# Order of SyncE's transfers and place of a small transpose in an attention layer with a quantised linear layer

## The chip, the cores and the metric

One Trainium2 chip (trn2), one of its cores. The metric is the device time of one execution in microseconds (us). A core has five engines that run side by side and wait for each other through semaphores: TensorE (PE; its weight loads are PEld), VectorE (DVE), ScalarE (ACT), GpSimd (POOL) and SyncE (SP), which here issues every DMA transfer. "SPq" in a row is SyncE's issue of a transfer, not the transfer itself.

## What is computed

One transformer layer in float32 on x of shape (2, 512, 512), 1,024 tokens in two batches: causal attention with 32 heads of 16, residual and layer norm, then a linear layer whose input is quantised per token to 8 bits and whose weights are 8 bits, residual and layer norm.

```python
q, k, v = (x @ W.T + b for each of Wq, Wk, Wv)          # (2, 32, 512, 16) each
scores = where(causal, q @ k.T / sqrt(16), -inf)
x = layernorm(x + (softmax(scores) @ v) @ Wo.T + bo)
x_scale = max(amax(abs(x), -1), 1e-8) / 127
x_q = clip(round(x / x_scale), -128, 127)
x = layernorm(x + (x_q @ weight_q.T) * x_scale * weight_scale + bias)
```

## The kernel before

The kernel first projects q and k (each split into parts whose products add up to full precision) and v. Then comes the attention loop: 16 blocks (NG = 16) of two heads in both batches. Every engine has its own program with its own `step(k, r, M)`, where k is the step and r = k mod 4; `rounds` runs four steps a pass of a hardware loop. Steps 1 to 3 and the last ones are written out ahead of and behind the loop.

The softmax is done with the scores in both orders. In step k TensorE works through six units (0 to 5) of a block, and in each unit:

- `scores` (L412, and the causal mask added by L420): scores of block k with queries on the partitions. VectorE's `maxima` (L736) takes the negated maximum of each query from them.
- `values` (L453): product of the probabilities of block k - 3 with v, in four of the six units.
- `scores_t` (L437): transposed scores of block k - 2, with the query's negated maximum added inside the product: three extra rows of `qr` hold it in three parts. ScalarE's exponential (L588) turns them into probabilities, and GpSimd (L981) zeroes what is masked on the diagonal.

The maxima of block k - 1 take this way in step k: GpSimd's `split_max` makes three bf16 parts of them (L960 to L966), TensorE's `max_rows` (L463) turns them into rows by a transpose, ScalarE copies the rows to SBUF (`negrows`, L601), and SyncE's `set_rows` (L260) moves them into the ring tile `qr` of that block, where `scores_t` needs them in unit 0 of step k + 1. The parameter `m` says where in a step the turn stands: on TensorE behind unit m, on ScalarE behind the first m exponentials. Before, TensorE's m is 2 (behind the third unit) and ScalarE's is 3; step NG has its own values, 1 and 2, in both kernels.

In step 1 TensorE also has the last block of the value projection (L372) to do, ahead of unit 2, and VectorE adds its bias (L724) before it goes on with the maxima.

SyncE issues in order, and each helper waits first: `stage` (L250, L252: q and k of the next block into the ring tiles, four transfers of 192 KB, once a step of `scores_t` is done), `move_out` (L268: the output of block k - 4, once ScalarE has copied it out of PSUM into `pv_sb`), in every fourth step (r = 3) `move_sums` (L274: the sums of exponentials of four blocks), and `set_rows`. In the last four steps it also loads the output weights (L327), sends the reciprocals of the sums to memory (`send`, L281) and reads them back spread over the heads (`spread`, L289). VectorE makes the reciprocals (L741), multiplies the outputs with them (`scaled`, L749) and, for the last two blocks, copies the outputs out of PSUM itself (L794).

Of the kernel before, what the change touches and what calls it, by code (L numbers as in the profile page):

```python
# [49 lines left out]
NG = H // GH  # L50
# [25 lines left out]
def build(nc, xT, x, WqT, bq, WkT, bk, WvT, bv, WoT, bo, WfT, ws, fb, out):  # L76
    recips = nc.dram_tensor("recips", (KC, B, P // HD, L), F32, kind="Internal").ap()
    with ExitStack() as ctx:
# [133 lines left out]
        def wait_pos(eng, s, v):  # L212

            if not isinstance(v, int) or v > 0:
                eng.wait_ge(s, v)
# [9 lines left out]
        def rounds(eng, first, last, body):  # L225

            with eng.Fori(first, last) as M:
                for r in range(4):
                    body(4 * M + r, r, M)
# [3 lines left out]
        def _(sp):  # L233
# [11 lines left out]
            def stage(n, r, m):  # L245

                wait_pos(sp, t_ready, UNITS * (n - 3))
                for hh in range(GH):
                    mine, to = slice(r + 4 * hh, P, P // HD), HALF * hh
                    sp.dma_start(qr[r][to:to + RB, :].bitcast(F32),  # L250
                                 slots_q[mine, m, :, :].bitcast(F32)).then_inc(staged[r], 16)
                    sp.dma_start(kr[r][to:to + RB, :].bitcast(F32),  # L252
                                 slots_k[mine, m, :, :].bitcast(F32)).then_inc(staged[r], 16)

            def set_rows(n, r):

                sp.wait_ge(mt_copied, n + 1)
                for hh in range(GH):
                    of = slice(hh * RM * B * KC, (hh + 1) * RM * B * KC)
                    sp.dma_start(qr[r][HALF * hh + RB:HALF * hh + RB + RM, :].bitcast(F32),  # L260
                                 negrows[of, :].bitcast(F32)).then_inc(rows_set[r], 16)

            def move_out(n, r, m):

                sp.wait_ge(pv_copied, n + 1)
                for b in range(B):
                    p = 2 * GH * HD * b + HD
                    sp.dma_start(outsum[32 * r:32 * r + 32, m, 0, b * L:(b + 1) * L],  # L268
                                 pv_sb[p:p + GH * HD, r, :]).then_inc(out_moved[r], 16)

            def move_sums(m):

                for hh, p in ((0, 0), (1, 3 * HD)):
                    sp.dma_start(sums[64 * hh:64 * hh + 64, m, :], pv_sb[p:P:64, :, :]).then_inc(sums_moved, 16)  # L274

            def send(m0, m1):

                sp.wait_ge(recip_done, m1)
                for m in range(m0, m1):
                    for hh in range(GH):  # L280
                        sp.dma_start(recips[m].rearrange("b (r hh) q -> hh (b r) q", hh=GH)[hh],  # L281
                                     sums[64 * hh:64 * hh + 64, m, :]).then_inc(recips_out, 16)

            def spread(m0, m1):

                sp.wait_ge(recips_out, 32 * m1)
                for m in range(m0, m1):
                    for b in range(B):
                        sp.dma_start(outsum[:, m, 1, b * L:(b + 1) * L],  # L289
                                     recips[m, b].unsqueeze(1).broadcast_to([P // HD, HD, L])).then_inc(recips_in[m][b], 16)  # L290
# [17 lines left out]

            def step(k, r, M):
                stage(k + 1, (r + 1) % 4, M + (1 if r == 3 else 0))  # L310
                move_out(k - 4, r, M - 1)
                if r == 3:
                    move_sums(M - 1)
                set_rows(k - 1, (r + 3) % 4)
            rounds(sp, 1, NG // 4 - 1, step)

            for r in range(4):
                k = NG - 4 + r
                if r < 3:
                    stage(k + 1, r + 1, KC - 1)  # L320
                move_out(k - 4, r, KC - 2)
                if r == 3:
                    move_sums(KC - 2)
                set_rows(k - 1, (r + 3) % 4)
                if r == 0:
                    for kk in range(KC):
                        sp.dma_start(wo_raw[kk][:, :], WoT[kk * P:(kk + 1) * P, :]).then_inc(wo_loaded, 16)  # L327
                if r == 1:
                    send(0, 2)
                if r == 2:  # L330
                    spread(0, 2)
            move_out(NG - 4, 0, KC - 1)
            send(2, 3)
            set_rows(NG - 1, 3)
            spread(2, 3)

            sp.wait_ge(staged[3], 64 * KC)
# [21 lines left out]
        def _(pe):  # L359
# [30 lines left out]
            def project_v(t):  # L390

                if t < 2:
                    pe.wait_ge(parts_done, 15 + t)
                else:
                    pe.wait_ge(v_done, 5 if t == 2 else 7)
                for k in range(KC):
                    project(5, k, t, banks[V_BANK[t]])


            def scores(k, r, u, peeled):  # L400

                i, bs, width = unit(u)
                if u == 0:
                    pe.wait_ge(staged[r], 16 * (k - r) + 64)
                if peeled:
                    wait_pos(pe, max_done, UNITS * k + u - 2)
                wait_pos(pe, exp_done, UNITS * (k - 2) + u - 1)
                dst = slot[(2 * u) % 3]
                for n, b in enumerate(bs):
                    for hh in range(GH):  # L410
                        rows_of = slice(HALF * hh, HALF * hh + RB)
                        nc.tensor.matmul(dst[:, hh, n * width:(n + 1) * width],  # L412
                                         qr[r][rows_of, b * L + i * P:b * L + (i + 1) * P],
                                         kr[r][rows_of, b * L:b * L + width], start=True, stop=False,
                                         skip_group_check=True)
                    for c in range(2):
                        for hh in range(GH):
                            half = slice(HALF * hh, HALF * (hh + 1))
                            at_col = (n + 1) * width - P + HALF * c
                            mm = nc.tensor.matmul(dst[:, hh, at_col:at_col + HALF], picks[half, c, :], mask[half, c, :],  # L420
                                                  start=False, stop=(c == 1), skip_group_check=True)
                mm.then_inc(s_ready, 1)
# [35 lines left out]
            def max_rows(n, r2):  # L458

                if isinstance(n, int) and n == 0:  # L460
                    pe.wait_ge(v_done, 6)
                wait_apart(pe, (negsplit, n + 1), (mt_copied, n))
                nc.tensor.transpose(mt[0:RM * S4 * KC, 0:P], negparts[r2][:, :, :, :].rearrange("p h r x -> p (h r x)"),  # L463
                                    ident[:, :]).then_inc(mt_ready, 1)

            def step(k, r, M, peeled=False, s=True, t=True, v=True, m=2, between={}):

                for u in range(UNITS):
                    if u in between:
                        project_v(between[u])  # L470
                    if s:
                        scores(k, r, u, peeled)
                    if v and u in PV_BETWEEN:
                        values(k - 3, (r + 1) % 2, PV_BETWEEN[u])
                    if t:
                        scores_t(k - 2, (r + 2) % 4, u, UNITS * k + u if s else UNITS * NG, not s)
                    if u == m:
                        max_rows(k - 1, (r + 1) % 2)
# [72 lines left out]
        def _(act):  # L551
# [35 lines left out]
                a = slot[(2 * u + 1) % 3][:, :, 0:len(bs) * width]  # L587
                nc.scalar.activation(o, a, ACT.Exp, scale=HD ** -0.5).then_inc(exp_done, 1)  # L588

            def step(k, r, M, t=True, v=True, m=3):  # L590

                if t:
                    wait_pos(act, pv_ready, k - 3)
                    for u in range(m):
                        exps(k - 2, r % 2, u)
                if m:

                    act.wait_ge(mt_ready, k)

                    wait_pos(act, rows_set[(r + 2) % 4], 8 * (k - r) + (32 if r >= 2 else 0))  # L600
                    nc.scalar.copy(negrows[:, :], mt[0:RM * S4 * KC, 0:P]).then_inc(mt_copied, 1)  # L601
                if t:
                    for u in range(m, UNITS):
                        exps(k - 2, r % 2, u)
                if v:
                    q = (r + 1) % 4
                    act.wait_ge(pv_ready, k - 2)
                    act.wait_ge(out_moved[q], 8 * (k - 3 - q) + 16)
                    act.wait_ge(sums_moved, 8 * (k - 3 - q) + 16)
                    nc.scalar.copy(pv_sb[:, q, :], pv[:, :]).then_inc(pv_copied, 1)  # L610
# [457 lines left out]
```

## Time and profile before

| | |
|---|---|
| device time, median of 3 runs | 285.66 us (284.66 to 286.17) |
| device time of the profiled execution | 285.66 us |
| span of the profiled execution, first to last instruction | 283.8 us |
| busy share of the span | PE 87%, DVE 65%, ACT 56%, POOL 38% |
| chain of work that ended last, by engine | PE 65%, DVE 13%, DMA 7%, ACT 6%, SPq 4%, issue 3%, POOL 1% |
| mean granted TensorE clock | 0.899 of full speed |

The span leaves out what lies ahead of the first and behind the last instruction, 1.9 us here. The chain of work that ended last is followed back from the last instruction: at each step to what released it, or to the instruction before it on its engine. Times in the rows below are counted from the start of the span.

### The profile page before, as it was taken

The numbers are of one execution on the slowest core, as the hardware profiler recorded it, in microseconds if no ns is written. First come the engines' busy times: TensorE is split into PE (matmuls) and PEld (weight loads), VectorE is DVE, ScalarE is ACT, GpSimd is POOL, SyncE is SP. The second block draws the span as 40 slices with busy tenths as digits, with TensorE's granted clock in tenths as the row PEclk, the third lists the DMA queues.
The fourth block names the chain that finished last, engine by engine and source line by source line (L and its number), as shares of the span: only waits on it lengthen the run. The fifth ranks groups of instructions, "written<-read, shape, count | busy, mean of one in ns | idle before, by whom it ended". The sixth has DMA issues, their size and how long they took to land.

```text
span 283.8 us, 5738 instructions
## 1 busy us (share of the span) xinstructions
PE 246.3 (87%) x1998; PEld 150.6 (53%) x2000; DVE 185.8 (65%) x285; ACT 157.8 (56%) x238; POOL 106.7 (38%) x194
## 2 busy tenths in 40 slices
PE   1999999999979999998999989899789977397661
PEld 1788888877756444544444444444332755274220
DVE  3465724325787678777677778667956318989983
ACT  5456844300016476776666767647759503667752
POOL 5000000300132354544345444425543490759961
PEclk9999999999985699999999999979957997689655
DMA  6765002490023555566765667873238440001222
GB/s 182 225 217 155 0 0 64 97 174 0 0 59 62 113 110 110 109 108 113 131 128 116 115 116 170 178 134 128 70 106 263 146 136 17 1 0 38 76 99 87
DMA packets 15746, 29.47 MB, mean 104 GB/s; under 512 B 3696, under 2 KB 4976, under 8 KB 15728
## 3 DMA queue, kind: packets, MB, share of 16 engines
q1 hardware_dynamic: 15728, 29.24, 43.6%
q8 instruction: 10, 0.16, 0.3%
q14 instruction: 8, 0.07, 0.1%
HBM read 11.80 MB, written 2.23 MB: 49 GB/s over the span
## 4 chain that ended last, share of the span: by engine, by line
PE 65%; DVE 13%; DMA 7%; ACT 6%; SPq 4%; issue 3%; POOL 1%; DVEq 0%; POOLq 0%
PE slot L372 16%; PE pv L453 15%; PE slot L437 10%; PE slot L412 9%; PE pv L372 5%; ACT probs L588 3%; PE mt L372 3%; DMA kr<-slots_k 2%; PE slot L420 2%; DVE negmax L736 2%; DVE z L874 2%; PE slot L520 2%; DMA outsum<-recips 2%; DVE x L829 1%; DVE z L812 1%
## 5 line engine op out<-in xcount | busy, mean ns | idle before, releaser
L736 DVE TENSOR_REDUCE negmax<-slot 128x2 f32<-128x1024 f32 (+2 forms) x96 | 97.5, 1045 | 31.5 <-PE slot L420 31.5
L588 ACT ACTIVATE probs<-slot 128x1024 f32<-128x1024 f32 (+1 forms) x96 | 84.3, 883 | 44.9 <-PE slot L437 44.6
L981 POOL TENSOR_SCALAR_AFFINE_SELECT probs<-probs 128x512 f32<-128x512 f32 x64 | 41.1, 644 | 71.5 <-ACT probs L588 71.5
L453 PE MATMUL pv<-probs,v_ring 128*32 128x128 f32 (+3 forms) x512 | 51.8, 483 | 1.5 <-ACT pv_sb L610 1.0
L437 PE MATMUL slot<-qr,kr 51*128 51x512 f32 (+3 forms) x256 | 48.4, 420 | 3.8 <-DVE negmax L736 2.5
L412 PE MATMUL slot<-kr,qr 48*128 48x512 f32 (+3 forms) x256 | 47.2, 390 | 2.9 <-DMA kr<-slots_k 1.5
L437 PEld LDWEIGHTS slot<-qr,kr 51*128 51x128 f32 x256 | 23.6, 202 | 39.9 <-DVE negmax L736 20.7
L412 PEld LDWEIGHTS slot<-kr,qr 48*128 48x128 f32 x256 | 25.7, 196 | 11.7 <-ACT probs L588 8.1
L420 PE MATMUL slot<-mask,picks 64*128 64x64 bf16 x512 | 31.1, 202 | 0.0
L372 PE MATMUL slot<-x_hi,w_hi 128*128 128x512 f32 x48 | 20.1, 418 | 5.8 <-DVE x_lo L697 5.8
L420 PEld LDWEIGHTS slot<-mask,picks 64*128 64x128 bf16 x512 | 15.8, 100 | 13.5 <-issue 7.3
L372 PE MATMUL slot<-x_hi,w_lo 128*128 128x512 f32 x48 | 19.7, 411 | 0.0
L372 PE MATMUL slot<-x_lo,w_hi 128*128 128x512 f32 x48 | 19.7, 410 | 0.0
L601 ACT CAST negrows<-mt 48x128 fp32r<-48x128 bf16 x16 | 3.9, 247 | 26.9 <-PE mt L463 26.9
L950 POOL MEMSET kr<- 128x1024 f32 x1 | 1.0, 954 | 47.6 <-PE mt L372 47.6
L500 PE MATMUL slot<-wo_hi,attn_r 128*128 128x512 f32 x40 | 14.7, 451 | 3.6 <-DVE attn_r L756 3.6
L520 PE MATMUL slot<-wf,xqT 128*128 128x512 bf16 x30 | 11.8, 534 | 5.1 <-ACT xqT L662 4.8
L453 PEld LDWEIGHTS pv<-probs,v_ring 128*32 128x32 f32 x512 | 11.2, 112 | 7.9 <-issue 3.6
L1016 POOL TENSOR_SCALAR qa<-qa 128x512 f32<-128x512 f32 x7 | 10.6, 1509 | 12.7 <-ACT qa L654 12.7
L372 PEld LDWEIGHTS slot<-x_hi,w_hi 128*128 128x128 f32 x48 | 9.7, 202 | 7.9 <-DVE x_lo L697 5.8
L697 DVE TENSOR_TENSOR w_lo<-raw,w_hi 128x512 fp32r<-128x512 f32 x12 | 7.9, 690 | 8.9 <-ACT w_hi L556 8.9
L960 POOL CAST negparts<-negmax 128x16 bf16<-128x16 f32 x16 | 3.6, 225 | 23.8 <-DVE negmax L736 23.8
(131 smaller groups left out, 376.3 us busy)
## 6 DMA issues: line engine op xcount, KB each, us to landing
qr<-slots_q SPq DMA_DIRECT2D x32, 192.0 KB, 4.2
kr<-slots_k SPq DMA_DIRECT2D x32, 192.0 KB, 4.5
raw<-in_xT SPq DMA_DIRECT2D x8, 256.0 KB, 3.9
outsum<-pv_sb SPq DMA_DIRECT2D x32, 64.0 KB, 3.9
outsum<-recips SPq DMA_DIRECT2D x8, 256.0 KB
xb<-in_x SPq DMA_DIRECT2D x1, 2048.0 KB, 10.1
out<-res SPq DMA_DIRECT2D x8, 256.0 KB, 2.0
raw<-in_WqT SPq DMA_DIRECT2D x4, 256.0 KB, 3.5
```

The costliest lines, as they stand in the source:

```text
L372: mm = nc.tensor.matmul(dst, lhsT, rhs, start=(k == 0 and n == 0), stop=(k == KC - 1 and n == 2))
L412: nc.tensor.matmul(dst[:, hh, n * width:(n + 1) * width], qr[r][rows_of, b * L + i * P:b * L + (i + 1) * P], kr[r][rows_of, b * L:b * L + ...
L420: mm = nc.tensor.matmul(dst[:, hh, at_col:at_col + HALF], picks[half, c, :], mask[half, c, :], start=False, stop=(c == 1), skip_group_chec ...
L437: mm = nc.tensor.matmul(dst[:, hh, c * width:(c + 1) * width], kr[r][rows_of, b * L + j * P:b * L + (j + 1) * P], qr[r][rows_of, b * L + j ...
L453: mm = nc.tensor.matmul(pv[32 * q:32 * q + 32, j * P:L], v_ring[r2][:, b * KC + j, 32 * hh:32 * hh + 32], probs[r2][:, off + s * w:off + ( ...
L500: mm = nc.tensor.matmul(rows[t % 5], attn_r[:, m, a, c], w[:, m, :], start=(m == 0 and n == 0), stop=(m == KC - 1 and n == 2))
L520: mm = nc.tensor.matmul(y2[t % 2], xqT[t % 2][:, k, :], wf[:, k, :], start=(k == 0), stop=(k == KC - 1))
L588: nc.scalar.activation(o, a, ACT.Exp, scale=HD ** -0.5).then_inc(exp_done, 1)
L697: nc.vector.tensor_tensor(to[:, k, :], raw[c % 4][:, :], h[:, k, :].bitcast(F32), ALU.subtract).then_inc(split_done, 1)
L736: nc.vector.tensor_reduce(o, a, AX.X, ALU.max, negate=True).then_inc(max_done, 1)
L981: nc.gpsimd.affine_select(out=v, in_=v, compare_op=ALU.is_ge, fill=0.0, base=0, pattern=[[0, S4], [1, P]], channel_multiplier=-1).then_inc ...
L1016: nc.gpsimd.tensor_scalar(qa[t % 2][:, :], qa[t % 2][:, :], MAGIC - 128.0, None, ALU.max).then_inc(clip_done, 1)
```

## The change

SyncE's `set_rows` stands directly behind `stage` in a step, ahead of `move_out` and `move_sums`, in the loop and in the four steps behind it; after them `set_rows(NG - 1, 3)` stands ahead of `move_out` and `send`. TensorE's default m becomes 1 and ScalarE's 2, so that the transpose stands behind a step's second unit, and the copy behind its second exponential. This holds for the steps that are written out too, step 1 among them.

```diff
             def step(k, r, M):
                 stage(k + 1, (r + 1) % 4, M + (1 if r == 3 else 0))
+                set_rows(k - 1, (r + 3) % 4)
                 move_out(k - 4, r, M - 1)
                 if r == 3:
                     move_sums(M - 1)
-                set_rows(k - 1, (r + 3) % 4)
             rounds(sp, 1, NG // 4 - 1, step)
...
                     stage(k + 1, r + 1, KC - 1)
+                set_rows(k - 1, (r + 3) % 4)
                 move_out(k - 4, r, KC - 2)
                 if r == 3:
                     move_sums(KC - 2)
-                set_rows(k - 1, (r + 3) % 4)
...
+            set_rows(NG - 1, 3)
             move_out(NG - 4, 0, KC - 1)
             send(2, 3)
-            set_rows(NG - 1, 3)
             spread(2, 3)
...
-            def step(k, r, M, peeled=False, s=True, t=True, v=True, m=2, between={}):
+            def step(k, r, M, peeled=False, s=True, t=True, v=True, m=1, between={}):
...
-            def step(k, r, M, t=True, v=True, m=3):
+            def step(k, r, M, t=True, v=True, m=2):
```

## Rows read from the trace of the kernel before

**Rows 1.** Chain of work that ended last, value products in unit 5 (start us, us, what)

```profile
132.28 0.78 PE pv L453 x8
...
141.62 0.78 PE pv L453 x8
...
157.56 0.78 PE pv L453 x8
...
174.06 0.78 PE pv L453 x8
```

**Rows 2.** The chain behind step 11, where rows of maxima land

```profile
165.45 2.18 DMA qr<-negrows
...
167.75 0.50 PE slot L437 x2
```

**Rows 3.** Timeline of SyncE in step 7, r = 3 (start us, us, queue, line, transfer)

```profile
129.29 1.31 SPq L268 DMA_DIRECT2D outsum<-pv_sb  x2
130.73 1.36 SPq L274 DMA_DIRECT2D sums<-pv_sb  x2
132.21 1.56 SPq L260 DMA_DIRECT2D qr<-negrows  x2
```

**Rows 4.** Timeline of a regular step (5) and the start of the next, all engines

```profile
111.78 0.50 PE L437 MATMUL slot<-qr,kr 51*128 51x512 f32 x2
111.85 0.22 POOL L966 TENSOR_TENSOR negparts<-negrest,negparts 128x16 bf16<-128x16 f32 x1
...
113.03 0.44 PE L437 MATMUL slot<-qr,kr 51*128 51x384 f32 x2
...
113.40 0.24 PE L463 MATMUL mt<-ident,negparts 128*48 128x128 bf16 x1
...
114.22 0.24 ACT L601 CAST negrows<-mt 48x128 fp32r<-48x128 bf16 x1
...
114.55 1.59 SPq L260 DMA_DIRECT2D qr<-negrows  x2
...
114.86 1.86 ACT L588 ACTIVATE probs<-slot 128x768 f32<-128x768 f32 x2 [0.40 <-PE slot L437]
...
117.69 0.49 PE L437 MATMUL slot<-qr,kr 51*128 51x512 f32 x2
```

**Rows 5.** Timeline of step 1 and the start of step 2

```profile
76.36 0.50 PE L372 MATMUL pv<-w_hi,x_hi 128*128 128x512 f32 x1
...
77.34 0.22 POOL L966 TENSOR_TENSOR negparts<-negrest,negparts 128x16 bf16<-128x16 f32 x1
...
79.43 0.69 DVE L724 TENSOR_TENSOR v_all<-pv,bv_all 128x512 f32<-128x512 f32 x1 [0.74 <-PE pv L372]
...
83.73 0.79 PE L437 MATMUL slot<-qr,kr 51*128 51x512 f32 x2 [1.16 <-DVE negmax L736]
```

**Rows 6.** Timeline of SyncE, step 12 and from step 16 on

```profile
173.87 1.84 SPq L327 DMA_DIRECT2D wo_raw<-in_WoT  x4
...
206.43 1.59 SPq L260 DMA_DIRECT2D qr<-negrows  x2
...
213.85 0.58 SPq L342 DMA_DIRECT2D xb<-in_x  x1
```

**Rows 7.** Timeline of TensorE, start of step 14 and unit 1 of step 16

```profile
184.67 0.50 PE L412 MATMUL slot<-kr,qr 48*128 48x512 f32 x2 [1.48 <-DMA kr<-slots_k]
...
205.87 0.24 PE L463 MATMUL mt<-ident,negparts 128*48 128x128 bf16 x1 [1.15 <-POOL negparts L966]
```

**Rows 8.** Timeline of VectorE, step 17

```profile
218.54 0.69 DVE L794 COPY pv_sb<-pv 128x512 f32<-128x512 f32 x1 [1.75 <-PE pv L453]
```

**Rows 9.** Page, transfers by line (KB each, median us from issue to landing)

```profile
xb<-in_x SPq DMA_DIRECT2D x1, 2048.0 KB, 10.1
```

**Rows 10.** The chain behind the loop, last sums' reciprocals

```profile
226.60 1.86 DMA recips<-sums
...
229.19 4.74 DMA outsum<-recips
```

## The prediction

> **What bounds the kernel now.** I read the page first (busy shares, then the chain of work that ended last), then the chain in order of time, then one regular step of the attention loop over all engines, then SyncE's issues step by step, then the start and the end of the loop, where the change works differently from its middle.
>
> The reader is to see three things. The chain runs mostly through TensorE, and in the loop it repeats: the value product of a step's last unit comes back 15.94 us after two steps, so a regular step takes 7.97 us [rows 1]. Two steps are longer. From 132.28 to 141.62 one step took 9.34, 1.37 too long; from 157.56 to 174.06 two steps took 16.50, 0.56 too long [rows 1]. Both are steps behind a fourth step of the round (r = 3), in which SyncE also issues the sums: there it goes outputs, sums, rows of maxima, one behind the other [rows 3], and TensorE's first transposed-score product of the next step starts when the rows land: issued at 165.45, landed 2.18 later at 167.63, product at 167.75 [rows 2].
>
> In a regular step the same rows are only just in time. In the step shown ScalarE has copied them at 114.46, SyncE issues from 114.55 (two issues in 1.59, so the second at about 115.35), and 2.18 later is 117.53; the product that needs them starts at 117.69 [rows 2, 4]. With the 0.12 that the late case shows between landing and product, nothing is left over. But the regular step is not set by the rows: the chain there is TensorE and ScalarE's exponentials, and the rows never stand in it. Rows that land earlier are worth something only where they were late.
>
> **The change part by part.**
>
> *Order on SyncE.* In a regular step the rows wait for ScalarE's copy, not for the outputs (copy done 114.46, issue 114.55 [rows 4]), so the order alone changes nothing there. In a fourth step the outputs start at 129.29, the sums at 130.73, and the rows at 132.21 [rows 3]. Without these 2.9 us ahead they would go as soon as the copy is done: 114.46 and two regular steps is 130.40 [rows 1, 4], so about 1.8 us earlier, more than the step was late. So both late steps lose their stall: minus 1.37 and minus 0.56. The outputs go some 2 us later, behind both row issues; their slot is used again four steps (32 us) later, which hides it. In a fourth step SyncE now ends with the sums, by my count 0.3 us into the next step; the staging that follows is needed a step later, and it costs nothing unless the staging has less room than that.
>
> *The turn in the middle steps.* TensorE's transpose moves from behind the third unit's product (113.03; it starts 0.37 later at 113.40) to behind the second's (111.78), so it could start at 112.15 [rows 4]. It needs GpSimd's last split, which ends at 112.07 [rows 4]; with a signal of 0.05 to 0.12 that is 112.12 to 112.19. The two meet: no wait, or some hundredths. Queued behind the transpose are the next unit's scores, and behind them the exponentials that close the loop, so any wait here is paid in every step. Lower bound 0, upper bound 0.1 in each of 12 loop steps, 1.2; nearest the rows is 0 to 0.04, and I take 0.3 in all. The third unit's exponential moves back by the transpose's cost, some 0.2 to 0.35; ScalarE sits idle 0.40 before the next one [rows 4], which hides it. The copy comes about 1 us earlier, so the rows get that much slack.
>
> *The turn in the second step, before the loop.* Here the cover is missing. After the second unit TensorE goes on at 76.36 with the last block of the value projection, while GpSimd's first split ends only at 77.56; the transpose stands at its old place behind that projection [rows 5]. Moved up, it waits until about 77.62, takes 0.17, and the projection starts at about 77.78 instead of 76.36: plus 1.42. Behind the projection wait VectorE's addition of the bias (79.43, released by it) and then five maxima in one run, and the third step's first product waits for these maxima (83.73, after 1.16 of idle [rows 5]). No cover stands between, so all 1.42 go through. In the third step the transpose moves from a busy place to one where TensorE waited for ScalarE: minus 0.2. Bounds: 0.9 if more of this is taken up, 2.2 if the longer idle time also lowers TensorE's clock.
>
> *Behind the 12th step.* The output weights (1 MB) are issued at 173.87 [rows 6], and the next staging lands behind them; TensorE waits 1.48 for it [rows 7]. That landing is set by SyncE and the transfers, which the change moves by only about 0.2 (rows go 1 us earlier there, the outputs take their place ahead of the weights). So of the 0.56 gained one step earlier only some 0.2 survive; the rest becomes a longer wait for the staging. Bounds 0 and 0.6.
>
> *The end.* In the last steps SyncE now puts the last rows ahead of outputs and reciprocals. The rows start at 206.43, when they are copied, as before [rows 6]. Behind them: outputs 1.3, the reciprocals' two issues 1.4. From the second of these, at 210.1, landing takes 1.86, and from the second spread issue, at 212.7, 4.74 [rows 10]: the spread is there at 217.4 instead of about 213. VectorE multiplies with it (0.65, till 218.05) before it copies the last block but one out of PSUM, at 218.54, a copy that the last value products wait for [rows 8]. Half a microsecond of cover is left: price 0, up to 0.6 if the spread is slower. The load of x, at 213.85 [rows 6], goes out at about 215.7 and lands 10.1 later [rows 9], at 225.8, about 1.9 later and across the last sums, whose transfer the end waits for: 0 to 1. On the other side the third group's sums are later, so VectorE's reciprocals and products move away from GpSimd's last split, for which TensorE waited 1.15 [rows 7]; of that the spread lets at most 0.9 through. I take plus 0.2, bounds minus 0.9 and plus 1.0.
>
> A rule of the Trainium skill speaks for that last gain (SBUF — State Buffer, section on the two separate sides of SBUF): VectorE with two operands in SBUF and GpSimd hold one port pair in turn, and the other blocks. GpSimd's wait here fits it; by the rule alone, without the late spread, the sum would be 1.1 lower.
>
> *Sum.* Against the profiled execution's own 285.66 us (283.8 of span and 1.9 around it), which is also the median of the three runs: minus 1.37, minus 0.2, plus 1.42, minus 0.2, plus 0.3, plus 0.2 = plus 0.15. Forecast 285.8 us: no change. Half a per cent, 1.43 us, is about what a measurement of this kernel can tell from no change.
>
> **The rivals.**
>
> *A, faster: the late steps' gain is kept whole and the end pays.* Then 0.56 instead of 0.2 survives, the turn costs nothing in the loop, and the end gives 0.9 to 1.2: 285.66 - 1.37 - 0.56 + 1.22 - 1.0 = 283.9. For it: the 1.15 wait for GpSimd [rows 7]. Against it: the spread has only 0.5 of cover, and the weights hold the staging. Chance 0.18.
>
> *B, slower: the turn becomes what the loop waits for.* TensorE's wait for the split then stands in every loop step. At 0.15 in 12 steps it is 1.8 instead of 0.3: 287.3. It decides from 0.12 a step on. For it: split end and earliest start are 0.08 apart [rows 4], less than the 0.12 of a signal seen. Against it: nothing in the rows is later than that, and the split itself would not move. Chance 0.18.
>
> *C, slower: the rows land no earlier.* The staging ahead of them is 768 KB on the same queue; if the rows, now right behind it, land only with its end and that is as late as now, the two late steps stay and only the start's 1.22 and the loop's 0.3 are added, 287.4. Against it: TensorE finds each regular staging in time, and the rows are needed after that. Chance 0.05.
>
> The Trainium skill (DMA: Bandwidth & Descriptors, section on queues, rings and completion order) says that a DMA engine takes descriptors in ring order. That is case C's mechanism; the rows of the late step, which land 2.18 after issue with no staging ahead, do not show it.
>
> **How the numbers follow.** Forecast, no change, 0.59, own range 284.4 to 287.0; A 0.18, B 0.18, C 0.05. Below 284.23 is faster: A's, and a little of the forecast's lower edge, 0.19. Above 287.09 is slower: B, C and the upper edge of start and end, 0.25. Within: 0.56. The range takes in A's middle and B's and leaves about 0.1 on each side: 283.8 to 287.8.
>
> **What would show it.** In the second step the transpose at about 77.6, ahead of the last projection block, and the third step's first product near 85.1. No stall behind the steps with sums; all regular distances 7.97 to 8.0; if they are 8.1, B is right. Rows issued about 1 us earlier in a step. The wait for staging behind the weights about 1.8. At the end the spread about 4 us later against the last products, and VectorE's copy there waiting for it or just not. The prediction is wrong if the second step's stall is taken up before 91, or if the copy at the end waits for the spread by more than 0.6.

## The result and the profile after

The changed kernel is slower: 307.37 us median of 12 runs (303.5 to 326.09) against 286.09 for the kernel before (284.03 to 294.79, 12 runs); ratio 1.0676, 95% interval 1.0636 to 1.0715. The forecast was 285.8 with 283.8 to 287.8. The medians here and below are of all runs, the ratios compare the fast ones alone, and the profiled execution of the changed kernel is a slow one, 325.4 us (span 323.6) at a mean granted clock of 0.747, where most of its runs take 303 to 309 at 0.82 to 0.85, so its rows show more low clock than those had.

The page of the profile after, the row of TensorE's granted clock in 40 slices, in tenths, and the group of the value products with the idle time ahead of them:

```profile
PEclk9999999997755555699579975555775589769755
...
L453 PE MATMUL pv<-probs,v_ring 128*32 128x128 f32 (+3 forms) x512 | 70.9, 645 | 6.2 <-ACT pv_sb L610 5.9
```

The same row of the page before, for comparison:

```profile
PEclk9999999999985699999999999979957997689655
```

Two things stand out: low clock through long parts of the loop, and 5.9 us in place of 1.0 in which TensorE waited for ScalarE's copy of a finished block out of PSUM (L610). The waits of TensorE by releaser, after (total, times, longest):

```profile
PE pv L453 <- ACT pv_sb L610: 5.9, 4, 2.0
...
PE mt L463 <- POOL negparts L966: 1.3, 1, 1.3
PE slot L437 <- DVE negmax L736: 1.1, 1, 1.1
```

and before:

```profile
PE slot L437 <- DVE negmax L736: 2.5, 2, 1.4
...
PE slot L437 <- DMA qr<-negrows: 1.2, 2, 0.7
PE mt L463 <- POOL negparts L966: 1.1, 1, 1.1
PE pv L453 <- ACT pv_sb L610: 1.0, 2, 0.7
```

The late rows are gone, as the change wants it: the wait for their DMA stands no more in the list after, and the stall of 1.4 us behind step 7, which the profile before puts down to the maxima, isn't there either (1.1 in place of 2.5). What ScalarE's copy waits for stands on SyncE and ScalarE around the step behind a fourth step. Order of time, after, SyncE's issues (start, duration):

```profile
143.49 0.55 SPq L252 DMA_DIRECT2D kr<-slots_k  x1
145.22 1.59 SPq L260 DMA_DIRECT2D qr<-negrows  x2
146.95 1.37 SPq L268 DMA_DIRECT2D outsum<-pv_sb  x2
148.46 1.36 SPq L274 DMA_DIRECT2D sums<-pv_sb  x2
```

and in the same stretch ScalarE, then TensorE (in brackets the idle time before and what ended it):

```profile
151.31 0.58 ACT L610 COPY pv_sb<-pv 128x512 f32<-128x512 f32 x1 [1.48 <-DMA sums<-pv_sb]
...
152.04 1.31 PE L453 MATMUL pv<-probs,v_ring 128*32 128x512 f32 x8 [1.58 <-ACT pv_sb L610]
```

Here lies the main cause. `move_sums` reads `pv_sb[p:P:64, :, :]`: all four slots of the tile. So ScalarE's first copy of the next round, 0.7 us into the next step, waits until the sums have landed (`sums_moved`), though it writes only one slot, whose output went out long ago: the transfer reads that slot's sums too. Before, the sums were issued ahead of the rows, 130.73 [rows 3], 1.58 behind the staging's end at 129.15; the copy followed them at 133.97 with no wait. Before, SyncE's last staging issue, then ScalarE's copy:

```profile
127.76 1.39 SPq L252 DMA_DIRECT2D kr<-slots_k  x1
...
133.97 0.58 ACT L610 COPY pv_sb<-pv 128x512 f32<-128x512 f32 x1
```

After, they go last, behind SyncE's wait for the copied maxima and behind two rows' and two outputs' issues, 4.42 behind the staging's end (148.46 less 144.04). PSUM's `pv` is not free until the copy is done, and TensorE's next value product stands behind it.

The second effect is the clock. Stretches of the loop after, by granted clock (us, busy time of each engine with its count of instructions, clock, share of DMA, GB/s):

```profile
84.50:135.60 51.10, 49.85 (x379) 25.28 (x374) 28.31 (x28) 24.18 (x32) 15.89 (x41) 0.50 0.39 80
...
152.75:166.30 13.55, 13.55 (x103) 6.39 (x99) 6.21 (x6) 6.00 (x9) 3.67 (x9) 0.50 0.45 92
...
190.30:231.20 40.90, 40.50 (x301) 18.99 (x301) 19.92 (x20) 18.92 (x26) 11.57 (x29) 0.50 0.51 118
```

and one regular step at either level:

```profile
106.03:118.82 12.79, 12.79 (x99) 6.17 (x101) 6.21 (x6) 5.91 (x8) 3.71 (x9) 0.50 0.36 76
171.75:179.71 7.96, 7.95 (x101) 4.06 (x101) 6.10 (x7) 5.81 (x8) 3.67 (x10) 1.00 0.60 118
```

At 2.4 GHz a step takes 7.96 us, as before [rows 1]; at 1.2 GHz 12.79, and TensorE is busy all of it. So a microsecond of low clock costs 1 - 7.96/12.79 = 0.38 us. Before, low clock set in during the same stall in step 2 (1.16 us, [rows 5]) and lasted 13.7 us; after, it set in as the equal stall that ends at 85.76 began, and lasted 51.2. Around the stalls that end at 152.04 and 190.70 stand 13.7 and 41.0 us more. By the mean granted clocks (0.747 of a span of 323.6 us, 0.899 of 283.8) the clock was low for 164 us after and 57 us before. 107 times 0.38 is 40, and the spans differ by 39.8: an estimate, for 0.38 is a regular step's. In the nine shorter runs of the changed kernel the same sum gives 88 to 112 us of low clock, which is 12 to 21 us of time.

### The profile page after: what moved, and what is told of

Its sections match the earlier page's. It is cut to its first block, busy times and chain, and to the rows that moved or that the text cites. A ratio compares the mean times of both kernels' runs of the same rounds, so it can differ in the third digit from the quotient of the medians.

```text
span 323.6 us, 5738 instructions
## 1 busy us (share of the span) xinstructions
PE 286.2 (88%) x1998; PEld 167.2 (52%) x2000; DVE 185.4 (57%) x285; ACT 158.7 (49%) x238; POOL 106.4 (33%) x194
## 4 chain that ended last, share of the span: by engine, by line
PE 72%; DVE 11%; DMA 5%; SPq 4%; issue 3%; ACT 3%; POOL 1%; ACTq 0%; DVEq 0%; POOLq 0%
PE pv L453 19%; PE slot L372 14%; PE slot L437 14%; PE slot L412 10%; PE pv L372 5%; PE slot L420 3%; PE mt L372 3%; DMA sums<-pv_sb 3%; DVE z L874 2%; PE slot L520 2%; DVE negmax L736 2%; DMA outsum<-recips 1%; SPq L260 1%; PE slot L500 1%; SPq L268 1%
## 5 line engine op out<-in xcount | busy, mean ns | idle before, releaser
L453 PE MATMUL pv<-probs,v_ring 128*32 128x128 f32 (+3 forms) x512 | 70.9, 645 | 6.2 <-ACT pv_sb L610 5.9
L437 PE MATMUL slot<-qr,kr 51*128 51x512 f32 (+3 forms) x256 | 60.2, 519 | 1.2 <-DVE negmax L736 1.1
L437 PEld LDWEIGHTS slot<-qr,kr 51*128 51x128 f32 x256 | 30.6, 262 | 52.9 <-DVE negmax L736 28.7
L412 PE MATMUL slot<-kr,qr 48*128 48x512 f32 (+3 forms) x256 | 57.2, 466 | 0.7 <-DVE negmax L736 0.7
L412 PEld LDWEIGHTS slot<-kr,qr 48*128 48x128 f32 x256 | 32.7, 251 | 7.3 <-ACT probs L588 2.5
L420 PE MATMUL slot<-mask,picks 64*128 64x64 bf16 x512 | 36.2, 226 | 0.0
L420 PEld LDWEIGHTS slot<-mask,picks 64*128 64x128 bf16 x512 | 18.7, 120 | 17.8 <-issue 14.7
L453 PEld LDWEIGHTS pv<-probs,v_ring 128*32 128x32 f32 x512 | 12.8, 130 | 15.2 <-issue 10.9
L1008 POOL TENSOR_TENSOR xb<-xb,bo_all 128x512 f32<-128x512 f32 x8 | 10.4, 1341 | 5.5 <-DMA xb<-in_x 5.5
```

The lines of the kernel that those rows point to most:

```text
L412: nc.tensor.matmul(dst[:, hh, n * width:(n + 1) * width], qr[r][rows_of, b * L + i * P:b * L + (i + 1) * P], kr[r][rows_of, b * L:b * L + ...
L437: mm = nc.tensor.matmul(dst[:, hh, c * width:(c + 1) * width], kr[r][rows_of, b * L + j * P:b * L + (j + 1) * P], qr[r][rows_of, b * L + j ...
L453: mm = nc.tensor.matmul(pv[32 * q:32 * q + 32, j * P:L], v_ring[r2][:, b * KC + j, 32 * hh:32 * hh + 32], probs[r2][:, off + s * w:off + ( ...
L1008: nc.gpsimd.tensor_tensor(xb[:, t, :], xb[:, t, :], bo_all[:, :], ALU.add).then_inc(xb_done, 1)
```

## The experiments

Two theories stood first. **S**: the sums, issued last, hold up ScalarE's copy. **T**: the earlier turn costs the time, by the wait in step 1 or by what it does to the clock (**T2**). Medians stand against the kernel before on the same chip (a ratio is given where there were runs enough for one); for 1 to 4 that is 289.52 us (282.95 to 291.35, 7 runs), for 5 to 8 289.14 (283.81 to 296.63, 23 runs), for 9 to 11 288.62 (281.77 to 294.43, 11 runs), for 12 and 13 289.74 (284.38 to 294.17, 15 runs).

**1. The order alone**: the change on SyncE, with the turn as before.

```diff
-            def step(k, r, M, peeled=False, s=True, t=True, v=True, m=1, between={}):
+            def step(k, r, M, peeled=False, s=True, t=True, v=True, m=2, between={}):
...
-            def step(k, r, M, t=True, v=True, m=2):
+            def step(k, r, M, t=True, v=True, m=3):
```

> SyncE's new order alone, the turn where it was (TensorE behind the third unit, ScalarE behind the third exponential). Theory S (sums: the transfer of the sums, now last in a fourth step, is late for ScalarE's next copy into the tile that it reads, TensorE idles about 1.6 us twice, and its clock falls after that): two idle times of 1 to 2.5 us on TensorE in steps 8 and 12, none in step 1, low clock behind them, 295 to 304 us. Theory T (turn: the wait for GpSimd in step 1 and the turn's new place in the loop cost the time): 284 to 287 us, full clock through the loop.

Measured: 304.19 us (300.78 to 309.47), 14.7 over before, at the upper end of what S expected. TensorE's waits and the stall of step 8, ScalarE above TensorE:

```profile
PE pv L453 <- ACT pv_sb L610: 8.7, 4, 2.9
```

```profile
134.79 0.59 ACT L610 COPY pv_sb<-pv 128x512 f32<-128x512 f32 x1 [2.45 <-DMA sums<-pv_sb]
...
135.52 1.87 PE L453 MATMUL pv<-probs,v_ring 128*32 128x512 f32 x8 [2.55 <-ACT pv_sb L610]
```

The stall is 1 us longer than in the changed kernel, since with the old turn the rows, and so the sums behind them, go 1 us later. Low clock came right behind both stalls of 2.5 in the middle of the loop, for 3.4 and 13.7 us; in its last steps stand 24 us more, around a third, of 2.87. The order alone is a large part of the loss.

**2. The turn alone**: m as in the change, SyncE's order as before. Against the changed kernel, and likewise in the last steps:

```diff
-                set_rows(k - 1, (r + 3) % 4)
                 move_out(k - 4, r, M - 1)
                 if r == 3:
                     move_sums(M - 1)
+                set_rows(k - 1, (r + 3) % 4)
```

> The turn's new place alone, SyncE in the old order (outputs, sums, rows). Theory S: no wait for the sums; only step 1's wait of about 1.3 us and at most one or two stretches of low clock near it: 286 to 290 us. Theory T: 300 us or more, with long stretches of low clock from step 1 on.

Measured: 292.61 us (288.28 to 296.58), 3.1 over before, between the two theories' ranges and nearer to S's; 1.5 us of waits for the copy. In its profile the low clock behind step 2's stall lasts 10.2 us. The turn alone does not give the loss.

**3. The change, with the sums directly behind the staging** (likewise in the last steps).

```diff
                 stage(k + 1, (r + 1) % 4, M + (1 if r == 3 else 0))
+                if r == 3:
+                    sp.wait_ge(pv_copied, k - 3)
+                    move_sums(M - 1)
                 set_rows(k - 1, (r + 3) % 4)
                 move_out(k - 4, r, M - 1)
-                if r == 3:
-                    move_sums(M - 1)
```

> The changed kernel with one edit: in a fourth step the sums are issued directly behind the staging, ahead of the rows, and only the outputs go behind the rows. Theory S: ScalarE's copy waits for no transfer, no idle time of TensorE in steps 8 and 12; 285 to 291 us, step 1's wait still there. Theory T: no change against the changed kernel, 303 us or more.

Measured: 298.37 us (290.79 to 299.61), between S's range and T's. The wait for the copy falls from 5.9 to 0.7, and the kernel is 8.9 us over before in place of 21.3. Low clock begins at 87.4 and lasts 34 us. What S leaves over led to T2.

**4. The change, with step 1's turn at its old place** (`step(1, 1, 0, True, t=False, v=False, m=2, ...)`).

> The changed kernel with one edit: in step 1 alone the turn stands behind the third unit again, behind the projection block. Theory S: step 1's 1.3 us of idle TensorE go, the two waits for the sums stay: 300 to 306 us, 1 to 3 us under the changed kernel. Theory T: 285 to 290 us.

Measured: 308.42 us (307.61 to 322.18), ratio 1.0823 (1.0601 to 1.1045); the wait for the copy is 5.9 again. That is above S's range too: taking step 1's wait away brought no gain that four runs can show.

**5. The changed kernel once more**, one execution.

> The changed kernel once more, unchanged, for a profile of an execution of the usual length. Theory S: 303 to 309 us, ScalarE's copy waits about 1.5 us for the sums' transfer behind each fourth step, TensorE idles about 1.6 us behind it, low clock follows in at least one of the two places. If the long low clock at the start of the first profile was what made it 325 us, it is shorter here.

Measured: 327.19 us at clock 0.745, not the usual length that was hoped for, with stalls of 1.57 and 1.58 for the copy in steps 8 and 12 and low clock of 51.2, 13.7 and 41.0 us at the places of the first profile.

**6. Edits 3 and 4 together.**

> The changed kernel with two edits: the sums directly behind the staging in a fourth step, and step 1's turn behind the third unit. The turn stands behind the second unit in the loop, the rows ahead of the outputs. Theory S: neither wait is left, 283 to 287 us, within 1.5 per cent of the kernel before. Theory T2 (the turn behind the second unit in the loop prolongs the low clock that starts in step 2, which would account for the 10 us that the early sums left over): 292 to 300 us, with a low stretch of 30 us or more from step 2 on.

Measured: 295.79 us (289.68 to 305.8, 12 runs), ratio 1.0156 (1.0074 to 1.0238). The wait for the copy is 0.9, low clock lasts 37.5 us from 83.4, as T2 expected.

**7. The wait taken away another way**: the sums stay last, but `pv_sb` is two tiles that the rounds use by turns, so that the copy writes a tile which the sums in flight do not read; step 1's turn as in 4, the loops of SyncE and ScalarE written out.

```diff
-                    sp.dma_start(sums[64 * hh:64 * hh + 64, m, :], pv_sb[p:P:64, :, :]).then_inc(sums_moved, 16)
+                    sp.dma_start(sums[64 * hh:64 * hh + 64, m, :], pv_sb[m % 2][p:P:64, :, :]).then_inc(sums_moved[m % 2], 16)
...
-                    act.wait_ge(sums_moved, 8 * (k - 3 - q) + 16)
-                    nc.scalar.copy(pv_sb[:, q, :], pv[:, :]).then_inc(pv_copied, 1)
+                    if m4 >= 2:
+                        act.wait_ge(sums_moved[m4 % 2], 32)
+                    nc.scalar.copy(pv_sb[m4 % 2][:, q, :], pv[:, :]).then_inc(pv_copied, 1)
```

> The changed order (rows, outputs, sums) with the wait itself taken away: outputs are copied into two tiles by turns, so that ScalarE's copy waits for the sums of the round before the last; step 1's turn behind the third unit, the loops of SyncE and ScalarE written out. Theory S: TensorE's values wait for ScalarE's copy no longer, 284 to 289 us although the sums land as late as in the changed kernel. If the late sums cost by something else than this wait (their transfers, SyncE's time), 300 us or more. Theory T2: 292 to 300 us with a long low stretch from step 2 on.

Measured: 295.15 us (289.86 to 303.88), ratio 1.0119 (1.0024 to 1.0214), against 308.42 for experiment 4, from which it differs in the tiles and the unrolling. TensorE's waits:

```profile
PE pv L458 <- DVE pv_sb L802: 3.6, 1, 3.6
...
PE pv L458 <- ACT pv_sb L617: 0.8, 1, 0.8
```

With the sums last and the wait gone, 13 us are gone. S holds for these; what is left over before lies in T2's range, with 37.5 us of low clock from step 2 on.

**8. Edit 3's order with the old turn everywhere.**

> The kernel before with SyncE's order in a fourth step alone changed to sums, rows, outputs (in the other steps rows, outputs); the turn where it was before. Theory S: no wait for sums, and the late rows behind fourth steps (1.4 and 0.6 us before) are gone: 282 to 286 us, at or under the kernel before. Theory T2: the same, as the turn is in its old place; it differs from e6 by 8 us or more, where S has 2 or less.

Measured: 289.69 us (287.87 to 293.75, 12 runs), ratio 1.0078 (1.0038 to 1.0119). Low clock at step 2's stall lasts 13.7 us. It differs from experiment 6 in the turn of steps 2 to 15 alone, and 6 is 6.1 us slower by the medians, where T2 expected 8. By the ratios it is 0.8%, with intervals that overlap: the four shortest runs of 6 (289.68 to 293.36) come near to those of 8. This speaks for T2 as a second cause, but does not settle it.

**9. The kernel before, with the sums alone moved** behind the rows (outputs, rows, sums), likewise in the last steps.

```diff
                 move_out(k - 4, r, M - 1)
-                if r == 3:
-                    move_sums(M - 1)
                 set_rows(k - 1, (r + 3) % 4)
+                if r == 3:
+                    move_sums(M - 1)
```

> This is the kernel before with one line moved: in a fourth step the sums go behind the rows of maxima (outputs, rows, sums) in place of ahead of them; the turn stays where it was before. Theory S (ScalarE's copy waits for the sums): they are issued 1.4 us later than before, land 1 us after the copy wants them, TensorE stands about 1 us behind steps 7 and 11 (and 15), the granted clock falls behind them, and the time is 297 to 306 us, 3 to 6% slower than before, though the rows come 1.4 us earlier. The rival theory (the turn, or the earlier rows, cost the time): nothing lost, and the late-rows stalls of 1.4 and 0.6 us are gone: 284 to 290 us.

Measured: 289.27 us (285.13 to 297.27), 0.7 over before, ratio 1.0132 (0.9921 to 1.0342). This missed what S expected of it. The wait is there, but small, and the clock did not fall behind it:

```profile
PE pv L453 <- ACT pv_sb L610: 3.6, 3, 1.3
```

That is 2.6 more than before, and the two late-rows stalls behind steps 7 and 11 (1.38 and 0.70; [rows 2] shows the second) are gone: a net of 0.5, which the measurement is too coarse to confirm. So the sums behind the rows cost nothing like 14.7 us; it is the outputs between them, 1.4 us more, that bring the stall to 2.5.

**10. Rows, sums, outputs**: the order of the change with the sums ahead of the outputs; old turn.

> The order rows, sums, outputs in a fourth step, with the turn as before: the rows early as the change wants them, the sums at the place that they had before (two DMAs behind the staging). Theory S: no wait of ScalarE's copy for the sums, no late-rows stall, 284 to 289 us, within 1% of before or a little faster. The rival theory (an early issue of the rows costs time by itself, whatever the sums do): as slow as the order alone with the sums last, 300 us or more.

Measured: 291.32 us (289.58 to 296.62), 2.7 over before, where experiment 1, from which it differs only in whether sums or outputs go first, is 14.7 over. The ratio, 1.0248 (1.014 to 1.0356), still puts it clearly above before, and S expected no wait: its stalls in steps 8 and 12 are 1.05 each. The low clock that followed those of experiment 1 isn't there:

```profile
133.07 0.58 ACT L612 COPY pv_sb<-pv 128x512 f32<-128x512 f32 x1 [0.95 <-DMA sums<-pv_sb]
...
133.80 1.07 PE L455 MATMUL pv<-probs,v_ring 128*32 128x512 f32 x8 [1.05 <-ACT pv_sb L612]
```

Its rows are never late, but the staging behind the weights is waited for 2.2 us, with 17 us of low clock around that wait.

**11. The same, with the turn in the second unit in steps 2 to 15.**

> As the order rows, sums, outputs, and with the maxima turned in the second unit in the loop alone (step 1 as before). Theory T2 (a turn in the second unit of the loop's steps lengthens the stretch of low clock that begins in step 2): 4 to 7 us over the same order with the old turn, with low clock from about 83 to 120 us in the profile. Without T2: the same time as the old turn within 2 us.

Measured: 301.81 us (290.06 to 304.09), 10.5 over experiment 10, more than the 4 to 7 that T2 expected; low clock from 82.5 for 37.5 us. That speaks for T2 again, but one of the six runs took 290.06, no longer than those of 10.

**12. and 13. Where the early turn counts.** Both have edit 3's order. In 12 the turn is in the second unit from step 4 on; in 13 in steps 2 and 3 alone.

```diff
-            step(2, 2, 0, True, v=False)
-            step(3, 3, 0)
+            step(2, 2, 0, True, v=False, m=2)
+            step(3, 3, 0, m=2)
```

(12, on TensorE; ScalarE's m is 3 there. In 13 the defaults are 2 and 3 and these calls have 1 and 2.)

> Sums directly behind the staging, so that the wait for them is gone; the turn in the second unit from step 4 on, and in the third unit in steps 1 to 3 as before. If it is the early turn in steps 2 and 3 that lengthens the low clock of step 2: low clock from about 83 us for 10 to 14 us, and 287 to 292 us. If it is the early turn of the loop's later steps: low clock to about 118 to 121 us again and 294 to 302 us.

> The other half: sums directly behind the staging, the turn in the second unit in steps 2 and 3 alone, and in the third everywhere else. If steps 2 and 3 carry the effect: low clock from about 83 us to about 118 to 121 us, and 294 to 302 us. If the loop's later steps carry it: 10 to 14 us of low clock there, and 287 to 292 us.

Measured: 12 took 290.67 us (283.89 to 298.17, 11 runs), ratio 1.0013 (0.992 to 1.0107); 13 took 297.21 (294.12 to 300.28), ratio 1.0331 (1.016 to 1.0503). The stretches behind step 2's stall, 12 first:

```profile
84.10:94.30 10.20, 9.99 (x75) 5.91 (x75) 6.72 (x7) 5.42 (x7) 3.66 (x9) 0.50 0.55 109
94.40:120.00 25.60, 25.20 (x308) 12.88 (x308) 19.02 (x19) 18.53 (x26) 11.21 (x28) 1.00 0.50 104
```

```profile
82.60:119.90 37.30, 36.50 (x275) 18.91 (x275) 21.51 (x21) 18.27 (x24) 12.22 (x32) 0.50 0.39 81
```

In these profiles the early turn in steps 2 and 3 keeps the clock low 27 us longer, 10 us of time by the two step lengths. 13 stands 6.5 over 12 by the medians and 3.2%, 9 us, by the ratios, whose intervals lie apart: here T2 is clear of the scatter. In the loop itself no cost of the early turn shows, and no gain: 12 is level with the kernel before, to about 1%. No version beat it.

## Why the prediction was wrong

**The step that failed** stands in *Order on SyncE*: "their slot is used again four steps (32 us) later, which hides it". It is true of the outputs, and was not asked of the sums: they read all four slots, the first of which is written again one step later. The same paragraph counted where SyncE would end ("with the sums, by my count 0.3 us into the next step"; it was 0.7), and asked only whether the staging can bear it. ScalarE's copy comes 0.7 us into that step and needs the sums landed. The profile before showed it all: issue, copy, and no wait between, a cover that the change used up. Price by experiment 1: 8.7 us of waits in place of 1.0, and low clock behind them; 14.7 us in all. Experiments 7 and 10, which take the wait away or shorten it, bring back 13 and 12.

**The second term, mis-sized**, is *The turn in the second step, before the loop*: plus 1.42 in the second step, minus 0.2 in the next, and at most 0.8 more for a lower clock. The wait itself came as predicted: the transpose waits 1.27 and starts ahead of the last projection block. From the start of the second unit's last mask product to the third step's first product it is 10.59 us in place of 7.53, so 3.06 more. After, before, and experiment 2:

```profile
75.17 0.23 PE L420 MATMUL slot<-mask,picks 64*128 64x64 bf16 x4
76.67 0.22 PE L463 MATMUL mt<-ident,negparts 128*48 128x128 bf16 x1 [1.27 <-POOL negparts L966]
76.82 0.50 PE L372 MATMUL pv<-w_hi,x_hi 128*128 128x512 f32 x1
...
85.76 0.80 PE L437 MATMUL slot<-qr,kr 51*128 51x512 f32 x2 [1.15 <-DVE negmax L736]
```

```profile
76.20 0.23 PE L420 MATMUL slot<-mask,picks 64*128 64x64 bf16 x4
```

```profile
75.09 0.23 PE L420 MATMUL slot<-mask,picks 64*128 64x64 bf16 x4
...
84.11 0.50 PE L437 MATMUL slot<-qr,kr 51*128 51x512 f32 x2 [1.16 <-DVE negmax L736]
```

In experiment 2 it is 9.02, so 1.49 more, as forecast; in the changed kernel the clock was low for 3.4 us behind the wait, and the term went past its bound of 2.2:

```profile
77.70:84.00 6.30, 5.67 (x46) 4.04 (x45) 2.54 (x4) 0.00 (x0) 1.41 (x2) 0.73 0.01 4
```

Yet without step 1's wait no gain was measured (308.42 in experiment 4). What costs more is the turn in steps 2 and 3, which the prediction had at minus 0.2 for the first of them: with it the low clock that was there before lasts longer, 6 to 7 us by the medians (8 against 6, 12 against 13), 2 and 9 us by the ratios. With the sums' 14.7 that makes 21 to 22 where the change measured 21.3; so close an agreement is luck, for these are medians from several chips that scatter by some us.

**What was right.** The late rows are gone. The regular step stays at 7.96 us at full clock, so rival B (the turn becomes what the loop waits for) is refuted, also by experiment 12. Rival C is refuted: no product waits for the rows. At the end of the changed kernel TensorE's 1.15 us for GpSimd's last split [rows 7] are gone, and VectorE's copies there wait for TensorE, not for the spread. No rival named the sums, and each of them was worth 2 us at most where the loss was 21: with 13.7 and 41.0 us of low clock around them, a stall of 1.6 us can cost several times its length (5 and 15 us by the step lengths, an estimate).

**What stays undecided.** TensorE runs at low clock through the last steps of the changed kernel, which gives VectorE time there. Where the clock was full up to that point, in experiments 12 and 7, the end does pay: in 12 VectorE's multiplications wait for transfers into `outsum`, the copy stands behind them, and TensorE waits 3.8 us for it (3.6 in 7) against 0.5 before. The prediction had up to 0.6 for this. So the gain of the earlier rows can be lost here, which no experiment tried by itself. VectorE, then TensorE in experiment 12:

```profile
213.61 0.69 DVE L751 TENSOR_TENSOR attn_f<-outsum 128x512 f32<-128x512 f32 x1 [2.12 <-DMA outsum<-pv_sb]
214.22 0.68 DVE L796 COPY pv_sb<-pv 128x512 f32<-128x512 f32 x1
...
215.05 4.50 PE L455 MATMUL pv<-probs,v_ring 128*32 128x512 f32 x32 [3.82 <-DVE pv_sb L796]
```

Behind the 12th step the wait for the staging was 1.48 before [rows 7], and 1.8 was forecast. In the experiments' profiles it is anything from 0.9 (6) to 3.1 (13), and at the low clock of the changed kernel it does not show.

**Open.** Why the clock rises 10 to 14 us behind step 2's stall in some kernels and 34 to 51 us behind it in others isn't settled. TensorE's waits there are the same in both (0.33 and 1.15 us in experiment 12, 0.34 and 1.16 in 13). In 12 the clock fell 1.6 us behind the stall, in 13 within it, which is a rival to the turn; but in 8 and 6 it fell within the stall in both, for 13.7 and 37.5 us. All seven kernels with the early turn in steps 2 and 3, other than experiment 2, show the long stretch; experiment 2, whose steps 2 and 3 have the early turn too, showed 10.2 us in its one profile. So the place of the turn makes the long stretch likely, not certain. Nor do the runs fix when a stall is followed by low clock: behind the sums' stalls of 1.05 to 1.32 (9 and 10, steps 8 and 12) it was not; behind those of 1.57 to 2.56 (the changed kernel, 1, 4 and 5) it was in seven of eight.

## What to carry to other kernels

When transfers change places in a queue, list for each one everyone who waits for its completion, not only its own data's next use: a transfer that reads a whole ring is in the way of the very next write into it. Look for waits that the profile shows as nothing because they are met with tenths of a microsecond to spare. And price a new TensorE stall with the clock: read from the profile how long the clock stayed low behind the nearest stall, and count that with the step lengths at both levels.

## What the runs showed of the hardware

The granted clock stayed at 1.2 GHz while TensorE was busy 49.85 of 51.1 us, and 40.50 of 40.90 (the windows above): it was working almost without a pause and was not given its full clock back. The Trainium skill (TensorE: Matmul & The Clock Gate, Part 1 on the clock gate) says that the low clock is the default and that activity releases it. That does not agree with these stretches as far as the records of TensorE's instructions show activity; the measurement stands.
